# Linear attention chunks in pairs, a ring of eight score buffers, and slot tiles one slot later

## What was changed

TensorE's loop over the chunks of the linear stage goes in steps of two: both chunks' scores, then both chunks' outputs, four chunks behind. WORK is used as eight buffers in place of four. The turns of the collected outputs, and their norms on VectorE, come one chunk number later, and the seventh of the eight falls behind the loop. ScalarE's copy of the collected outputs moves from n % 4 = 2 to n % 4 = 3 through LAG. E_TILE goes from 1 to 2: the expert tiles of `between` take slots 2 to 26 in place of 1 to 25.

```diff
--- before.py
+++ after.py
@@ -75,7 +75,7 @@
 NS = len(STEPS)
 ATT = G * NS
 CHUNKS = G * NT
-LAG = 3
+LAG = 4
 SPLIT_AT = [(b, n) for b in (1, 2) for n in (16, 17, 18, 20, 21, 22, 24, 25)]
 
 
@@ -109,7 +109,7 @@
 
 
 E_TURN, E_OT, E_WO, E_AGG, E_RSA, E_RSB, E_NRM, E_NT, E_X1 = 0, 1, 2, 4, 4, 5, 6, 7, 14
-E_ROPE, E_V, E_TILE, E_MAX = 8, 12, 1, 18
+E_ROPE, E_V, E_TILE, E_MAX = 8, 12, 2, 18
 SLOTS = 34
 
 
@@ -644,7 +644,7 @@
                         pe.wait_ge(o_copied, b * 16)
                 for j in range(J):
                     last = nc.tensor.matmul(PS[32 * j:32 * j + HD + 1, 4 + u % 2, cols], VL[:, c, 4 * g + j, :],
-                                            WORK[:, n % 4, tile(j)], start=True, stop=(c == 0),
+                                            WORK[:, n % 8, tile(j)], start=True, stop=(c == 0),
                                             tile_position=(0, 32 * j))
                 if c:
                     if n == 1:
@@ -909,16 +909,20 @@
                 max_pieces(b + 2, pieces[1:])
 
             def linear(b, soft):
-                for n in range(CHUNKS):
+                for n in range(0, CHUNKS, 2):
                     linear_scores(b, n)
+                    linear_scores(b, n + 1)
                     if n >= LAG:
                         linear_outputs(b, n - LAG, not soft)
-                    if n % 4 == 3 and n > 4:
-                        turn_outputs(b, n // 4 - 1)
+                        linear_outputs(b, n + 1 - LAG, not soft)
+                    if n % 4 == 0 and n > 4:
+                        turn_outputs(b, n // 4 - 2)
                     if soft:
                         soft_output(b - 1, n)
+                        soft_output(b - 1, n + 1)
                 for n in range(CHUNKS - LAG, CHUNKS):
                     linear_outputs(b, n, not soft)
+                turn_outputs(b, 6)
 
             def between(b):
 
@@ -1018,9 +1022,9 @@
             def linear(b, soft):
                 for n in range(CHUNKS):
                     act.wait_ge(ls_full, b * CHUNKS + n + 1)
-                    if n >= 4:
-                        act.wait_ge(lpv_done, b * CHUNKS + n - 3)
-                    nc.scalar.copy(WORK[:, n % 4, :], PS[:, n % 3, :]).then_inc(ls_copied, 1)
+                    if n >= 8:
+                        act.wait_ge(lpv_done, b * CHUNKS + n - 7)
+                    nc.scalar.copy(WORK[:, n % 8, :], PS[:, n % 3, :]).then_inc(ls_copied, 1)
                     if n % 4 == LAG - 1 and n > 4:
                         act.wait_ge(lpv_done, b * CHUNKS + n - LAG + 1)
                         copy_outputs(n // 4 - 1, 4 + (n // 4 - 1) % 2)
@@ -1153,7 +1157,7 @@
             def linear(b):
                 for n in range(CHUNKS):
                     wait_then(ls_copied, b * CHUNKS + n + 1)
-                    causal(WORK[:, n % 4, :].rearrange("p (j q) -> p j q", j=J), J, ls_masked)
+                    causal(WORK[:, n % 8, :].rearrange("p (j q) -> p j q", j=J), J, ls_masked)
                     if b and n in (8, 12):
                         add_bias(b, n == 12)
                 if not b:
@@ -1648,10 +1652,11 @@
                 for n in range(CHUNKS):
                     if (b, n) in SPLIT_AT:
                         split_weights(SPLIT_AT.index((b, n)))
-                    if n % 4 == 3 and n > 4:
-                        norm_outputs(b, n // 4 - 1, LIN_EPS)
+                    if n % 4 == 0 and n > 4:
+                        norm_outputs(b, n // 4 - 2, LIN_EPS)
                     if soft:
                         soft_output(b - 1, n)
+                norm_outputs(b, 6, LIN_EPS)
 
 
             def add_rows(b, choice, tiles):
```

## The program it belongs to

```python
# layer 1: causal linear attention (phi = elu + 1), as a scan over time
kv = kv + einsum('bhd,bhe->bhde', kt, vt); ksum = ksum + kt
out_t = einsum('bhd,bhde->bhe', qt, kv) / (einsum('bhd,bhd->bh', qt, ksum)[..., None] + EPS)
x = layernorm(x + out @ Wo.T + bo)
# layer 2: causal softmax attention with rope, and top-2 of 8 experts
h = x + attention(rmsnorm(x, g1))
y = h + moe(rmsnorm(h, g2))            # silu(x @ wg) * (x @ wu) @ wd
x = layernorm(x + y)
```

## Baseline

| | |
|---|---|
| median of 3 runs | 1195.64 us (1195.51 to 1196.69) |
| the profiled execution's own time | 1193.36 us |
| its span | 1191.6 us |
| mean granted TensorE clock | 0.928 |
| TensorE busy (matmul) | 1001.0 us, 84% |
| VectorE busy | 822.7 us, 69% |
| ScalarE busy | 589.0 us, 49% |
| GpSimd busy | 408.0 us, 34% |
| chain that ended last | PE 55%, DVE 25%, ACT 6%, issue 5% |

### One profiled run, no edit

One profiled execution on the slowest core, in us unless ns is written; L12 is line 12 of the kernel. 1 busy time (PEld: TensorE's weight loads), 2 busy tenths in 40 slices (PEclk: granted clock), 3 DMA queues, 4 the chain that ended last, 5 costly groups with the idle time before them and its releaser, 6 DMA issues.

```text
span 1191.6 us, 24604 instructions
## 1 busy us (share of the span) xinstructions
PE 1001.0 (84%) x8488; PEld 584.0 (49%) x8488; DVE 822.7 (69%) x1933; ACT 589.0 (49%) x984; POOL 408.0 (34%) x594
## 2 busy tenths in 40 slices
PE   4865799988767999889988999889988999898892
PEld 1542234335532343357775343357775343287891
DVE  6335978775679797755778797753778786047774
ACT  1532056666320566755442566665452566745561
POOL 3430011225210114256542114255541354223771
PEclk8886899999767999999999999999998999989996
DMA  3503332143032000331250000331250010121422
GB/s 110 167 2 97 78 116 84 53 135 106 2 96 66 19 4 18 107 105 30 54 152 21 20 4 18 102 101 38 54 152 25 15 29 15 32 84 51 121 71 82
DMA packets 66142, 78.50 MB, mean 66 GB/s; under 512 B 12694, under 2 KB 47766, under 8 KB 65766
## 3 DMA queue, kind: packets, MB, share of 16 engines
q1 hardware_dynamic: 60134, 64.86, 18.9%
q0 software_dynamic: 5888, 12.07, 4.3%
HBM read 52.12 MB, written 27.92 MB: 67 GB/s over the span
## 4 chain that ended last, share of the span: by engine, by line
PE 55%; DVE 25%; ACT 6%; issue 5%; DVEq 4%; DMA 2%; POOL 1%; SPq 1%; POOLq 0%; ACTq 0%
PE PS L747 9%; PE PS L822 9%; PE PS L805 8%; DVE MXP L1453 8%; PE PS L866 6%; PE PS L875 3%; ACT WORK L1058 3%; PE PS L646 3%; PE PS L666 2%; PE PS L629 2%; PE PS L653 2%; PE PS L750 2%; PE PS L674 2%; PE PS L883 2%; DVE WORK L1716 1%
## 5 line engine op out<-in xcount | busy, mean ns | idle before, releaser
L1058 ACT ACTIVATE WORK<-PS 128x1024 f32<-128x1024 f32 (+3 forms) x384 | 292.2, 813 | 267.1 <-PE PS L805 265.8
L1453 DVE TENSOR_REDUCE MXP<-PS 128x1 f32<-128x512 f32 (+3 forms) x608 | 360.6, 656 | 41.5 <-PE PS L750 20.4
L1150 POOL TENSOR_SCALAR_AFFINE_SELECT WORK<-WORK 128x256 f32<-128x256 f32 (+1 forms) x384 | 189.2, 501 | 564.9 <-ACT WORK L1058 466.8
L747 PE MATMUL PS<-KS,QS 128*128 128x512 bf16 (+3 forms) x768 | 235.1, 347 | 38.8 <-DVE MXP L1453 27.3
L805 PE MATMUL PS<-QS,KS 128*128 128x512 bf16 (+3 forms) x768 | 178.3, 327 | 7.6 <-ACT WORK L1058 6.9
L822 PE MATMUL PS<-WORK,VS 128*9 128x512 f32 (+3 forms) x1536 | 159.9, 488 | 7.8 <-POOL WORK L1150 6.9
L747 PEld LDWEIGHTS PS<-KS,QS 128*128 128x128 bf16 x768 | 76.0, 99 | 181.6 <-DVE MXP L1453 125.5
L1190 POOL DMA_INDIRECT out_rows<-WORK,SCATTER x92 | 94.4, 1026 | 114.9 <-ACT WORK L1088 105.1
L805 PEld LDWEIGHTS PS<-QS,KS 128*128 128x128 bf16 x768 | 63.5, 98 | 91.4 <-ACT WORK L1058 47.7
L750 PE MATMUL PS<-CSTB 128*128 128x128 bf16 x512 | 104.9, 232 | 0.0
L1023 ACT COPY WORK<-PS 128x512 f32<-128x512 f32 x128 | 74.3, 589 | 47.2 <-PE PS L629 47.2
(11 more groups left out here) (218 smaller groups left out, 1385.3 us busy)
## 6 DMA issues: line engine op xcount, KB each, us to landing
q_parts<-PARTS SPq DMA_DIRECT2D x48, 128.0 KB, 2.3
QS<-q_parts SPq DMA_DIRECT2D x64, 96.0 KB
KS<-k_parts SPq DMA_DIRECT2D x64, 96.0 KB
QS<-q_parts SPq DMA_DIRECT2D x64, 64.0 KB
KS<-k_parts SPq DMA_DIRECT2D x64, 64.0 KB
k_parts<-PARTS SPq DMA_DIRECT2D x24, 128.0 KB, 2.3
KS<-out_rows SPq DMA_DIRECT2D x6, 512.0 KB, 6.2
XT<-in_x_cols SPq DMA_DIRECT2D x4, 512.0 KB, 3.7
```

The source lines that it names most:

```text
L747: last = nc.tensor.matmul(PS[:, bank, m * n:(m + 1) * n], QS[:, 2 * g + j // 2, tile(qt)], KS[:, 4 * g + j, k0:k0 + n], start=True, stop=n ...
L1058: nc.scalar.activation(probs[:, at % 2, 2 * pair:2 * pair + 2, 0:n], PS[:, 2 * pair:2 * pair + 2, 0:n], ACT.Exp, scale=SCALE).then_inc(exp ...
L1150: pool.affine_select(out=v, in_=v, compare_op=ALU.is_ge, fill=0.0, base=0, pattern=[[0, heads], [1, P]], channel_multiplier=-1).then_inc(d ...
L1453: nc.vector.tensor_reduce(MXP[:, slot, heads[0]:heads[0] + len(heads), qt], src, AX.X, ALU.max).then_inc(ring_read, 1)
```

## Timing with the edit

New time over old: 0.9872, so faster.

| | before | after |
|---|---|---|
| median | 1195.65 us (4 runs) | 1180.62 us (4 runs, 1178.77 to 1181.1) |
| ratio | | 0.9872, 95% interval 0.9849 to 0.9896 |
| profiled execution: own time | 1193.36 us | 1180.73 us |
| its span | 1191.6 us | 1179.0 us |
| mean granted TensorE clock | 0.928 | 0.930 |

What follows compares the result with a forecast made beforehand. TensorE was taken to set the pace in linear stages, with waits for VectorE's chain in three. Three times 3.6 us plus 2.5 gave 13.3, tiles 1.4: 14.7 us gained, so 1181 us, range 1174 to 1190.

Steps and rivals of the forecast that it cites:

- Alternations cost 0.22 us, a pair saves one: TensorE, linear stages: each alternation costs 0.22 us; pairs drop one in two, 16 a stage less some, about 3 us.
- TensorE waits 3.46 us for VectorE's normalization in three stages, and savings ahead of that only lengthen the wait: Three linear stages with the softmax layer's tail: TensorE idles 3.46 us for VectorE; savings before that point only lengthen this.
- The chain ends about 2.7 us sooner with the norms one slot later: VectorE, stages with softmax tail: residual sum runs ahead of the first norm, third falls behind the chain: about 2.7 us earlier.
- GpSimd keep up throughout: Linear stages: GpSimd, at 0.6 us a mask, keeps up while TensorE sets the pace at 0.89 us a chunk.
- After the chain, seven pairs give 1.5 us: TensorE, three stages with a softmax tail: after the end of VectorE's chain, seven pairs of chunks save 1.5 us.
- The end costs 0.6 us more: End of the linear stage: last two turns lie back to back with a norm between, costing 0.6 us more.
- 3.6 us in each of three stages: Stages with a softmax tail: 2.7 us from the chain and 1.5 from pairs, less 0.6 at the end: 3.6 us each.
- The first linear stage brings 2.5 us: The first linear stage, outside the three that carry a softmax tail, gains 2.5 us.
- The tiles bring 0.7 us in each of two stages: Expert tiles one slot later let the layer's transposes go first: 0.7 us gained in each of two stages, 1.4 us.

Runs made afterwards that it cites:

- the repeat: The changed kernel run again as it is, beside the kernel with only turns and norms later: 1178.33 us, ratio 0.9863 to the kernel before.

## Afterwards

### Why the prediction was right

The prediction gave 1181 us, a gain of 14.7 us; the kernel took 1180.62 us, ratio 0.9872 (0.9849 to 0.9896). The mechanism is right, and so is the total. That the two agree within 0.4 us is in part luck: several terms were off and made up for each other, and the repeat gained 17.4 us.

The gain has two causes of about equal size. With the output norms and turns one chunk later, VectorE ends the chain that TensorE waits for about 2.7 us sooner in a stage (16.6 to 13.9 us); with chunks in pairs, TensorE changes between full columns and column tiles half as often, at 0.25 us each time. With only the turns and output norms one chunk later on TensorE and VectorE the kernel took 1186.81 us, 0.7% less than before. With pairs, eight buffers, four chunks behind and the later tiles, but the norms at their old place in VectorE's loop, it took 1186.14 us, ratio 0.9931. With both it takes 1180.62 us. By the ratios the first brings 8.4 us and the second 8.2, together 16.6; the kernel with both is 15.0 us faster by its medians, and 17.4 in the repeat (1178.33 beside 1195.76). Taken out of the changed kernel one at a time they cost 5.1 us (single chunks, 1185.67 us) and 5.5 us (old norm numbers). So they may overlap by some microseconds; the intervals, of about 2 us to either side, don't settle it.

**Alternations cost 0.22 us, a pair saves one: right.** A pair takes 1.53 us where two single chunks took 1.78. With chunks taken singly and all else changed the kernel took 1185.67 us, so the pairs bring 5.1 us.

**TensorE waits 3.46 us for VectorE's normalization in three stages, and savings ahead of that only lengthen the wait: right.** With pairs and the norms at their old place, the wait grew to 4.04 us in two of the stages while the chain took 16.6 and 16.7 us. From first scores to last turn the three stages were then only 0.6, 1.2 and 0.8 us shorter than before, and the first linear stage, without such a chain, 3.5 us.

**The chain ends about 2.7 us sooner with the norms one slot later: right in two of three stages.** From the first residual addition to the turns it took 16.6 us before and 13.9 us after in two of the stages. In the first of the three it took 15.2 us. There GpSimd's mask, queued behind an addition that waited for a load, held TensorE for 2.39 us. The prediction had GpSimd keep up throughout. Such waits are no matter of the first stage alone: in the repeat they were 1.65, 0.27 and 1.98 us.

**After the chain, seven pairs give 1.5 us: the pairs are sized right, and the term leaves out the clock.** From the turns to the last outputs the third stage went from 18.56 to 15.12 us, 3.4 us. Six pairs, at 0.25 us, make 1.5 us of it. Another 0.45 us is one chunk's scores that the pairs put ahead of the turns (12 chunks of scores follow them, 13 before), and 0.70 us is the seventh turn, which moved behind the last outputs. A new wait of 0.67 us for ScalarE's copy takes off as much. That leaves 1.5 us, and it goes with the clock: behind the wait of 3.47 us TensorE was granted 0.72 over six microseconds and its turns took 1.69 us; behind the wait of 1.82 us it was granted 1.00 and they took 1.09 us. The Trainium skill, in "TensorE: Matmul & The Clock Gate", under HAM oscillation, describes this: a wait for data leaves the engine at half rate for the work that follows. The trace agrees: 1.97 us for turns behind a wait of 4.04 us, 1.09 us at full clock.

Two comparisons support the 1.5 us, though no run changed the clock by itself. The kernel with nothing but the later tiles runs the same linear stages as the kernel before, with the same waits of 3.47 us. Its clock over the six microseconds from the turns on was 0.55, 0.56 and 0.50, for 0.72, 0.73 and 0.72 before, and its time from turns to last outputs 19.4, 19.4 and 19.7 us, for 18.4, 18.5 and 18.6. And in the changed kernel the second stage, clock 0.72 from the turns on, needed 15.94 us without any wait; the third, at 1.00, needed 15.12 - 0.67 = 14.45 us without its wait.

The clock was won back only in places. In the changed kernel it fell in the second stage, behind 2.09 us, and in the first during the wait of 2.39 us for the mask. In the repeat it fell in the second, behind 1.85 us (the turns took 1.53 us), and in the third during the wait of 1.98 us for a mask. With single chunks and the norms later, where TensorE waited 1.11 to 1.36 us for the chain, it stayed at 1.00 in the six microseconds behind the turns of all three. The prediction counted the shorter wait and not the clock behind it.

The first of the three stages loses again in this part: a norm behind VectorE's weight splitting held TensorE for 2.18 us.

**The end costs 0.6 us more: too much.** The last turn waits 1.08 us for the norm between the last two turns. It came 2.07 us behind the last outputs in place of 1.11 us (1.31 in one stage), but 0.70 us of that is the seventh turn, which before stood in the loop. The net cost is 0.1 to 0.3 us.

**3.6 us in each of three stages: right as a sum only.** From the first scores to the last turn the three gained 1.5, 4.4 and 5.2 us, 11.1 us for 10.8 predicted. What the first lost to the mask and to the weight splitting, the second and third won by the terms that the prediction left out.

**The first linear stage brings 2.5 us: right in size.** From its first scores to its last turn it went from 32.40 to 30.22 us in the profiled execution, 2.2 us, and to 28.95 us in the repeat, 3.5 us. In the first of these the granted clock was 0.77 from 40 to 52 us, where in the kernel before and in the repeat it was 1.00. With single chunks it took 32.96 us (all else changed) and 32.74 us (only turns and norms later), so it is the pairs that bring this gain.

**The tiles bring 0.7 us in each of two stages: not shown.** Alone the later tile gave a ratio of 1.0 (0.9987 to 1.0012). The changed kernel without it took 1182.02 us, 1.4 us more, inside the intervals. If it brings anything, it does so only with the rest.

### What to carry to other kernels

Where two engines run fixed programs beside each other, the place of a small job in the other engine's order can be worth as much as less work: short output norms and turns moved by one chunk number brought 8.4 us here. Find the long wait that recurs in each stage, follow it into the engine that ends it, and look there for waits and jobs that its result doesn't need. Then count what the engine loses behind the wait too, by the granted clock of the next microseconds. The duration of the first instructions alone can miss it, since here the clock sometimes fell a microsecond later. And compare stages up to the same piece of work: a turn that moved behind the last outputs looked like a gain of 0.70 us up to these.

### What the runs showed of the hardware

A wait of TensorE can cost more than its length. From the turns on, the granted clock over six microseconds was 0.72 or 0.73 behind waits of 3.46 and 3.47 us in the kernel before, 0.72 behind 1.85 and 2.09 us, and 1.00 behind 1.82 us and behind 1.11 to 1.36 us. The length of the wait did not decide it alone: behind another wait of 2.09 us, in the changed kernel with the tiles in their old slots, it was 1.00. The turns took between 1.09 and 1.97 us where it fell, and 1.09 us where it stayed. The same stage, with the same waits, lost more in one execution than in another: 18.4 to 18.6 us from turns to last outputs at 0.72, and 19.4 to 19.7 us at 0.50 to 0.56. What such a fall cost in the changed kernel was 1.5 us (15.94 and 14.45 us without waits). An alternation between full columns and column tiles and back costs 0.25 us in a stream that waits for nothing else.
